# Adding the two key blocks of late queries on GpSimd before the softmax denominators are summed on TensorE

**Trace summary.** The page is one execution under the profiler, slowest core; times in us unless marked ns, Lnnn a source line. Parts: engine busy times, 40 slices in busy tenths (PEclk is TensorE's granted clock), DMA queues, the critical chain, the costliest instruction groups (busy, mean ns, idle before and its releaser), DMA issues.

```text
span 1579.6 us, 42212 instructions
## 1 busy us (share of the span) xinstructions
PE 1499.8 (95%) x13034; PEld 1190.4 (75%) x13034; DVE 1259.8 (80%) x4401; ACT 921.5 (58%) x2313; POOL 603.1 (38%) x1000
## 2 busy tenths in 40 slices
PE   4999999999789999999999999999999999999997
PEld 3888888888467777777777777777777777777775
DVE  5675657666778898888888898888888898888883
ACT  4444434443556666666656666666656666666664
POOL 4100000002444455444545454444544454444543
PEclk8999999999999999999999999999999999999999
DMA  5401111010310101010100101010000101010000
GB/s 172 97 25 44 43 44 40 28 38 7 106 41 20 26 12 33 3 32 6 30 17 18 29 6 33 3 32 8 28 17 18 32 5 32 3 32 10 27 11 5
DMA packets 78637, 47.92 MB, mean 30 GB/s; under 512 B 26096, under 2 KB 71664, under 8 KB 78576
## 3 DMA queue, kind: packets, MB, share of 16 engines
q1 hardware_dynamic: 78576, 47.20, 10.8%
HBM read 29.34 MB, written 17.83 MB: 30 GB/s over the span
## 4 chain that ended last, share of the span: by engine, by line
PE 42%; DVE 16%; ACT 11%; issue 5%; POOL 0%; DMA 0%; ACTq 0%; DVEq 0%; POOLq 0%
PE pj L984 7%; PE dn L1134 6%; PE av L1134 6%; ACT qt L1306 5%; DVE qt L1426 5%; DVE kw L1431 5%; PE sc L1107 5%; PE mx L1057 3%; DVE kwb L1421 3%; PE sc L1115 2%; PE sc L1108 2%; PE mx L1150 2%; PE mx L1062 2%; DVE qb L1421 2%; PE mx L1058 2%
## 5 line engine op out<-in xcount | busy, mean ns | idle before, releaser
L1626 POOL TENSOR_SCALAR_AFFINE_SELECT prob<-prob 128x256 f32<-128x256 f32 x512 | 229.6, 472 | 436.2 <-ACT prob L1311 436.2
L1464 DVE CUSTOM_DVE_ANT_0 junk<-mx,const 128x128 bf16<-128x128 f32 (+1 forms) x1024 | 303.4, 353 | 28.6 <-PE mx L1058 27.8
L1311 ACT ACTIVATE prob<-sc 128x384 f32<-128x384 f32 x512 | 235.3, 485 | 106.0 <-PE sc L1108 102.6
L715 PE MATMUL ph<-xhl,w 128*128 128x512 f32 x864 | 225.3, 410 | 8.9 <-DVE hid L545 8.6
L1306 ACT COPY qt<-mx 32x256 f32<-32x256 f32 x256 | 92.8, 363 | 196.7 <-PE mx L1093 191.9
L400 ACT ACTIVATE silu<-ph 128x512 f32<-128x512 f32 x144 | 85.2, 597 | 199.5 <-PE ph L715 199.4
L715 PEld LDWEIGHTS ph<-xhl,w 128*128 128x128 f32 x864 | 161.1, 193 | 47.0 <-DVE hid L545 11.8
L1107 PE MATMUL sc<-qt,k 128*128 128x256 f32 x512 | 164.6, 403 | 16.1 <-ACT prob L1311 14.5
L545 DVE TENSOR_TENSOR hid<-ph,silu 128x512 f32<-128x512 f32 x144 | 97.0, 689 | 85.6 <-ACT silu L400 84.3
L1618 POOL TENSOR_TENSOR tok_k<-rcos_k,rsin_k 128x256 f32<-128x256 f32 x128 | 118.3, 945 | 115.2 <-DVE rsin_k L1407 115.2
L1107 PE MATMUL sc<-qt,kw 128*128 128x256 f32 x512 | 156.7, 388 | 0.0
(11 more groups left out here) (189 smaller groups left out, 3407.1 us busy)
## 6 DMA issues: line engine op xcount, KB each, us to landing
xt_d<-xhl SPq DMA_DIRECT2D x16, 256.0 KB, 2.5
nt_d<-nhl SPq DMA_DIRECT2D x16, 256.0 KB, 2.5
a_nt<-nt_d SPq DMA_DIRECT2D x16, 256.0 KB, 2.7
a_nk<-nt_d SPq DMA_DIRECT2D x16, 256.0 KB, 2.6
a_xt<-xt_d SPq DMA_DIRECT2D x16, 256.0 KB, 2.7
vc<-vs_d SPq DMA_DIRECT2D x256, 4.0 KB, 1.5
ks_d<-s_kt SPq DMA_DIRECT2D x16, 192.0 KB, 2.4
ks<-ks_d SPq DMA_DIRECT2D x64, 48.0 KB, 1.8
```

The source lines that it names most:

```text
L715: last = nc.tensor.matmul(ph[:, 2 * c + j, :], w[wi], x[xi], start=(n == 0), stop=(n == 2))
L1311: nc.scalar.activation(prob[g % 2][:, i, j, :], sc[:, j, 0:TQ], ACT.Exp, scale=SCALE).then_inc(s["exp_done"], 1)
L1464: nc.vector.tensor_tensor_reduce(out=junk[:, n, 0:width], in0=bank[:, at:at + width], in1=cst("mask")[:, T - width:T], scale=1.0, scalar=- ...
L1626: ins = nc.gpsimd.affine_select(out=at[j], in_=at[j], compare_op=ALU.is_ge, fill=0.0, base=0, pattern=[[0, 2], [1, P]], channel_multiplier=-1)
```

**Timings so far.**

| | before |
|---|---|
| median of 3 runs | 1584.0 us (1582.87 to 1585.48) |
| span of the profiled execution | 1579.6 us |
| PE (TensorE matmul) busy | 1499.8 us, 95% |
| DVE (VectorE) busy | 1259.8 us, 80% |
| ACT (ScalarE) busy | 921.5 us, 58% |
| POOL (GpSimd) busy | 603.1 us, 38% |
| chain that ended last, largest shares | PE 42%, DVE 16%, ACT 11% |
| of it, by line | PE pj L984 7%, PE dn L1134 6%, PE av L1134 6% |

**Task.**

```python
B, T, C = (16, 256, 128)
N_HEAD = 16; V_HEAD = 32; NOPE = 32; ROPE_D = 64

def _attn(q, k, v, causal):
    scale = 1.0 / math.sqrt(q.shape[-1])
    s = jnp.einsum('bhqd,bhkd->bhqk', q, k) * scale
    if causal:
        Tq, Tk = (s.shape[-2], s.shape[-1])
        mask = jnp.tril(jnp.ones((Tq, Tk), dtype=bool))
        s = jnp.where(mask, s, jnp.finfo(s.dtype).min)
    return jnp.einsum('bhqk,bhkd->bhqd', jax.nn.softmax(s, axis=-1), v)
...
a1 = _attn(q, k1, v1, causal=True)
a2 = _attn(q, ks, vs, causal=False)
a3 = _attn(q, kw, vw, causal=True)
out = g[:, 0] * a1 + g[:, 1] * a2 + g[:, 2] * a3
```

**Patch.** For the denominators, GpSimd adds the second half of the first key block's probabilities (queries 128 to 255) to the second key block's, for both branches of a head, into a new tile `both`. TensorE then sums queries 0 to 127 from `prob` and queries 128 to 255 from `both`, each with one matmul that starts and stops its own accumulation. The matmuls with the values are as before.

```diff
+        both = [sb(f"both{i}", [P, HG, 2, P]) for i in range(2)]
...
                     for kt in range(NT):
                         for i in range(HG):
-                            if kt == 0 and j == 0 and not what:
+                            rows = slice(i * VH, (i + 1) * VH)
+                            if what:
+                                right = prob[par][:, i, j, 0:T] if kt == 0 else prob[par][:, i, j, T:TQ]
+                                last = nc.tensor.matmul(av[rows, j, kt * P:T], v[:, kt, i * VH:(i + 1) * VH], right,
+                                                        start=(kt == 0), stop=(kt == NT - 1))
+                                continue
+                            if kt == 0 and j == 0:
                                 pe.wait_ge(s["masked"], st * 4 + i + 1)
-                            left = v[:, kt, i * VH:(i + 1) * VH] if what else cst("ones")
-                            dst = (av if what else dn)[i * VH:(i + 1) * VH, j, kt * P:T]
-                            right = prob[par][:, i, j, 0:T] if kt == 0 else prob[par][:, i, j, T:TQ]
-                            last = nc.tensor.matmul(dst, left, right, start=(kt == 0), stop=(kt == NT - 1))
+                            if kt == 1 and j == 0:
+                                pe.wait_ge(s["summed"], st * 4 + i + 1)
+                            right = both[par][:, i, j, :] if kt else prob[par][:, i, j, 0:P]
+                            last = nc.tensor.matmul(dn[rows, j, kt * P:(kt + 1) * P], cst("ones"), right, start=True, stop=True)
                     return last
...
                     ins.then_inc(s["masked"], 1)
+                    pool.wait_ge(s["masked"], step(b, g) * 4 + i + 1)
+                    nc.gpsimd.tensor_tensor(both[g % 2][:, i], blocks[:, :, P:T], blocks[:, :, T:TQ], ALU.add).then_inc(s["summed"], 1)
```

More of the change, by code:

```diff
@@ L872, in attend @@
                  "rq rk q_copied k_copied q_add k_add kn_copied kr_copied k1b_ready ksb_ready qb_ready kwb_ready qt_ready kt_ready qn_rows kn_rows mrow "
-                 "max_op exp_done masked vbd_ready g_ready log2 rec2 log13 rec13 n13 n2 att13 att_ready out_ready gate pgate").split()
+                 "max_op exp_done masked summed vbd_ready g_ready log2 rec2 log13 rec13 n13 n2 att13 att_ready out_ready gate pgate").split()
         s = {n: sem("a_" + n) for n in names}
```

**Predicted.** TensorE, by streamed columns and issue, was taken to bound each step's second half; 0.4 us a step saves 26 us, less 6 us of stalls: 1584 - 20 = 1564 us, 1554 to 1578 us in 8 of 10 cases.

**Effect.** The kernel now needs 1.0% less time.

The kernel takes 1567.06 us after the change (1566.16 to 1570.48), against 1584.47 us for the kernel before, timed beside it (1582.87 to 1585.48). The ratio is 0.9898, with a 95% interval of 0.9883 to 0.9912. By the medians it gained 17.4 us, 1.1%; by the ratio 1.0%, 16.2 us.

A forecast was written before the change was run, and what follows sets the result against it.

The forecast's parts named there:

- Where the kernel is bound: Second half of a step: the chain of waits stays on TensorE, bound by columns streamed and issue; both sums on it.
- What a sum saves: Each denominator sum on TensorE, 0.79 us: a third is 0.26 us, taken as 0.2 us since issue doesn't shrink.
- The add of the fourth head: GpSimd's last add of a step ends near 1018.8; TensorE may stall 0.1 us in the first sum, 6 us overall.
- The sum: Whole kernel: 26 us saved in 64 steps, less 6 us of stalls, leaves 20 us: 1584 - 20 = 1564 us.
- The adds of the other heads: GpSimd's adds for three heads, about 0.74 us each by an add of the same size, fit in its idle time.
- The way to a slower kernel: VectorE's casts lengthen 0.25 us each under GpSimd's adds, delaying the fourth head's sum: about 1609 us; slower by over 0.2%: 0.08.

**Why the prediction was right.**

The main cause of the outcome: TensorE bounds the half of a step in which both denominator sums lie, and their matmuls got a third fewer columns. With one of the two sums changed, the second, the kernel took 1569.98 us, a ratio of 0.9919 (0.9898 to 0.994), and that sum fell from 0.79 to 0.57 us. With both changed it takes 1567.06 us, a ratio of 0.9898 (0.9883 to 0.9912). The first sum brings little, as it waits for the fourth head's add on GpSimd and takes 0.72 us; with that one add left out, so that one head's late denominators lack the first key block, it takes 0.57 us and the kernel 1558.71 us.

The mechanism was right in its main steps, and the time of 1564 us was off by 3.1 us. Part of that closeness is luck: the saving of the sums was put too low by 2.2 us and the stall for the fourth head's add by 3.6 us, and these two errors go against each other.

- **Where the kernel is bound.** The prediction said that TensorE's own work sets this stretch, so that what a sum loses, the step loses. That holds. One sum 0.22 us shorter made a step 0.22 us shorter (70.96 to 70.07 us for four steps). With both sums 0.22 us shorter, in a kernel without the adds, it was 0.40 us of 0.44 us, so a tenth is given back there. It goes right behind the first sum: the time from its end to the value products was 0.37 or 0.38 us in most of the steps, in place of 0.33 us, as TensorE's matmul for the row maxima waits for VectorE.
- **What a sum saves.** Predicted 0.2 us for each sum, from a third of 0.79 us less what doesn't shrink with the columns. Measured 0.22 us, or 28.2 us for both sums over 64 steps, where 26 us were predicted. 384 columns for each column group took 0.79 us and 256 took 0.57 us: 0.22 us for 128 columns and, on a straight line through the two, 0.13 us that stays. The Trainium skill, in "TensorE: Matmul & The Clock Gate", Part 3 (Packing small matmuls), says that matmuls whose outputs lie in different 32-partition strips run side by side in the array. The trace agrees: on the chain of the kernel before, the two score matmuls of one head and branch with the same 256 and 128 columns, at the full width of 128 output partitions, took 0.43 and 0.22 us in a row. For four heads one after another that would be 2.6 us, an estimate from these two times, and the sum of four heads took 0.79 us.
- **The add of the fourth head.** Predicted: not free, a stall of 0.1 us a step, 6 us in all. The mechanism was right and the size too small: the first sum takes 0.72 us, and 0.57 us where that one add is left out, so the stall is 0.15 us, 9.6 us over 64 steps. The prediction had the end of the add nearly right, 0.4 us after the sum's start where 0.34 us was measured. It was wrong on when TensorE wants it: it said 0.34 to 0.49 us after the start, and the trace without that add shows 0.26 us. By its own times the stall was 0.05 us at most, so its 0.1 us was a guess and not worked out. The kernel without that add took 1558.71 us, ratio 0.9834 (0.9818 to 0.9851), as short as kernels with no adds at all. Four steps are 0.54 us shorter there, 8.6 us over 64, a little less than the stall, as some is given back behind the sum. With the add done twice, the kernel took 1620.28 us, as 0.81 us more of lateness came out as 0.81 us more for each step.
- **The sum.** The prediction had 26 us less 6 us, a gain of 20 us. Measured were 28.2 us less 9.6 us, which is 18.6 us; four steps became 1.07 us shorter, which is 17.1 us over 64, and the time fell by 17.4 us by the medians and 16.2 us by the ratio, 2.4 us to either side. So the larger stall and 1.2 us that no term accounts for take 4.8 us off, the larger saving adds 2.2 us, and of the 20 us 17.4 us is left.
- **The adds of the other heads.** Predicted: hidden in GpSimd's idle time. That holds. With the four adds alone and TensorE's work unchanged the kernel took 1583.46 us, a ratio of 1.0005 (0.9994 to 1.0015). GpSimd's idle time ahead of the masks fell from 436.2 to 281.0 us.
- **The way to a slower kernel.** The prediction named casts on VectorE that get longer under GpSimd's adds, with little weight. It didn't happen: the query and the window key casts took 684 and 863 ns in the mean before, and 681 and 864 ns with the adds alone. In the changed kernel none of the 256 adds overlaps one of these casts. What lengthens the key cast is the mask, before as after: in the step that is compared here the cast takes 0.92 us, with a mask that starts 0.03 us ahead of it, and in 14 of the 64 steps, where GpSimd does nothing beside it, it takes 0.69 us. The pair of masks takes 1.22 us against 0.77 us. The query cast meets a mask too, but starts 0.38 us ahead of it; it stays at 0.68 us, and it is the pair of masks that gets longer, 0.93 us. The Trainium skill, in "SBUF — State Buffer", section "Who interferes with whom", says that VectorE and GpSimd share a pair of ports, that a cast can take it for the whole instruction, and that a GpSimd instruction then waits, or the other way round. These times agree, in both orders. By the same section an add placed on a cast would have cost time, and no run here tried that.

**What to carry to other kernels.**

Work moved to an engine with idle time is judged by its last piece, not by its sum: here 186.7 us of adds that nobody waited for cost nothing, and with TensorE reading the sums only the fourth head's add of 0.73 us came late, by 0.15 us a step. Compare when the last operand is ready with when the consumer gets to it. Where matmuls sit on the chain of waits with nothing but TensorE around them, fewer columns come back nearly in full; test it by changing one of two equal places. A wait inside a run of overlapping matmuls need not show as idle time: compare the group's length with an equal group elsewhere in the same trace.

**What the runs showed of the hardware.**

Four more semaphore waits in front of matmuls, all of them already met, cost nothing that these runs show: four steps took 69.36 us with them and 69.38 us without. A matmul that is released by GpSimd's add started 0.04 us after the add ended. Two value products in a row, with the columns of the old sum each, took 1.44 us, 0.72 us for one, while the old sum standing by itself took 0.79 us. So about 0.07 us of a lone group goes into its start or end; which of the two wasn't told apart. A key cast of 96x1024 elements from float32 to bfloat16 on VectorE took 0.69 us alone and 0.92 us when GpSimd had begun a mask just before; a query cast of that size that began before the mask stayed at 0.68 us, and the masks took longer instead.
